# A two-layer graph network: inputs of the output stages and of the typed projection loaded one stage earlier, node rows stored by partition, word scatters spread differently, six pairs of step data held in layer 1

### What does this kernel compute?

```python
h = relu(layernorm(x))
# layer 0: attention over the edges of each destination
enh = h + 0.1 * query_emb
Q, K, V = enh @ Wq + bq, enh @ Wk + bk, enh @ Wv + bv
scores = (Q[dst] * (K[src] + 0.2 * rel_w[edge_type_64])).sum(-1) / 8     # per head
w = softmax of scores over the edges of one dst
agg = segment_sum(w * V[src], dst)
msgs = where(deg > 0, agg, V)
x = x + layernorm(msgs @ Wo + bo + h) * gamma + beta
h = relu(layernorm(x))
# layer 1: weights by node type, softmax over the edges of one (dst, relation)
k, q, v = typed_linear(h, Wk1, bk1), typed_linear(h, Wq1, bq1), typed_linear(h, Wv1, bv1)
k_rel, v_rel = k @ rel_att[r], v @ rel_msg[r]                            # for 6 relations
att = (q[dst] * k_rel[et6, src]).sum(-1) * rel_pri[et6] / 8
t = mean over the relations present of segment_sum(softmax(att) * v_rel[et6, src])
out = typed_linear(t, Wa, ba) * alpha + h * (1 - alpha)                  # alpha = sigmoid(skip)[type]
x = x + where(has_msg, layernorm(out) * ln_g[type] + ln_b[type], h)
```

### What was edited?

Four tensors of node rows now lie in DRAM as [partition, tile, feature], a new one (`xd`) among them, which the projection of layer 0 writes as a copy of x. The loads of output 0 are issued in merge 0, those of the typed projection in output 0, and those of output 1 in merge 1; the values of kv0 and the joined rows, which the merges themselves change, are still loaded in the output stages, the first five tiles one by one. In output 1 SyncE issues the joined rows in place of ScalarE. Word scatters: one for four steps in place of eight in both edge stages' code (55 in stage 0, from 27), 14 in merge 0 (from 28), 3 for each tile in output 0 (from 2); the typed projection sends the rest (248, from 287). The ring of step data of layer 1 has six places in place of three. The making of the type rows moves to the end of output 0, and the turns of VectorE there are unrolled. The diff, cut to its core:

```diff
-        self.hd = dram("hd", [N, D], FP)
-        self.x1d = dram("x1d", [N, D], FP)
-        self.h1d = dram("h1d", [N, D], FP)
+        self.xd, self.hd, self.x1d, self.h1d = [dram(name, [P, NT, D], FP) for name in ("xd", "hd", "x1d", "h1d")]
...
-        hdt = g.hd.rearrange("(t p) d -> p t d", p=P)
...
+            sp.dma_start(g.xd[:, :, :], g.X1[:, :, :]).then_inc(h_stored, 16)
             for i in range(NIT):
                 sp.wait_ge(h_ready, i * NU + NU)
-                sp.dma_start(hdt[:, bass.ds(i * NU, NU), :],
+                sp.dma_start(g.hd[:, i * NU:i * NU + NU, :],
...
+METAR1 = 6
...
+        ring = METAR if layer == 0 else METAR1
...
-        meta = sb("meta", [128, METAR, 2, MW], BF)
+        meta = sb("meta", [128, ring, 2, MW], BF)
...
-                if j % 8 == 7:
+                if j % 4 == 3:
                     g.send_words(nc, 1)
...
-                if p >= METAR:
-                    sp.wait_ge(hot_ready, p - METAR + 1)
+                if p >= ring:
+                    sp.wait_ge(hot_ready, p - ring + 1)
...
+            load_ahead(sp)
...
-                g.send_words(nc, 28)
+                g.send_words(nc, 14)
...
+class Output0Inputs:
+
+
+    def __init__(self, ctx, nc, g):
+        sb = lambda name, shape, dt: sbuf(ctx, nc, "o_" + name, shape, dt)
+        sem = semaphores(ctx, nc, "oi_")
+        self.Wt = sb("W", [128, 2, D], FP)
+        self.bob, self.gab, self.beb = sb("bo", [P, D], FP), sb("gamma", [P, D], FP), sb("beta", [P, D], FP)
+        free = g.Qs[:, :, :, :].rearrange("p t s d -> p (t s d)")
+        self.type_rows = free[:, 0:2 * N].bitcast(I32)
+        self.v0 = free[0:P, 2 * N:2 * N + 2 * NT * D].bitcast(FP).rearrange("p (t d) -> p t d", d=D)
+        self.loaded = sem("loaded")
+        self.types_loaded = sem("types_loaded")
+        self.node_loaded = [sem(f"node_loaded{i}") for i in range(NIT)]
+
+    def load(self, sp, g, Wo, bo, gamma, beta, node_type):
+        sp.dma_start(self.Wt[:, :, :], Wo.rearrange("(c k) n -> k c n", c=2)).then_inc(self.loaded, 16)
+        for to, vec in ((self.bob, bo), (self.gab, gamma), (self.beb, beta)):
+            sp.dma_start(to[:, :], row_bc(vec, P)).then_inc(self.loaded, 16)
+        for i in range(NIT):
+            rows = slice(i * NU, (i + 1) * NU)
+            for to, at in ((g.X1, g.xd), (g.Hn, g.hd)):
+                sp.dma_start(to[:, rows, :], at[:, rows, :]).then_inc(self.node_loaded[i], 16)
+        sp.dma_start(self.type_rows, row_bc(node_type, 128)).then_inc(self.types_loaded, 16)
...
+class TypedInputs:
+
+
+    def __init__(self, ctx, nc):
+        sb = lambda name, shape, dt: sbuf(ctx, nc, "t_" + name, shape, dt)
+        sem = semaphores(ctx, nc, "ti_")
+        self.Wt = sb("W", [128, D // 128, NTY, 3 * D], FP)
+        self.bt = sb("b", [TROWS, 3 * D], FP)
+        self.R = sb("R", [128, 2, H // 2, NR * DK], FP)
+        self.pri = sb("pri", [128, H // 2, NR], FP)
+        self.loaded = sem("loaded")
+        self.bias_loaded = sem("bias_loaded")
+        self.rel_loaded = sem("rel_loaded")
+
+    def load(self, sp, Wk, bk, Wq, bq, Wv, bv, rel_att, rel_msg, rel_pri):
...
+class Output1Inputs:
+
+
+    def __init__(self, ctx, nc):
+        sb = lambda name, shape, dt: sbuf(ctx, nc, "f_" + name, shape, dt)
+        sem = semaphores(ctx, nc, "fi_")
+        self.Wt = sb("W", [128, D // 128, NTY, D], FP)
+        self.by_type = sb("by_type", [TROWS, 3 * D + 1], FP)
+        self.loaded = sem("loaded")
+        self.w_loaded = sem("w_loaded")
+        self.node_loaded = [sem(f"node_loaded{i}") for i in range(NIT)]
+
+    def load(self, sp, g, Wa, ba, skip, ln_g, ln_b):
+        load_three_times(sp, self.by_type[:, 3 * D:3 * D + 1], skip.rearrange("(n a) -> n a", a=1), self.loaded)
+        for n, vec in enumerate((ba, ln_g, ln_b)):
+            load_three_times(sp, self.by_type[:, n * D:(n + 1) * D], vec, self.loaded)
+        for n in range(NTY):
+            sp.dma_start(self.Wt[:, :, n, :], Wa[n].rearrange("(c k) n -> k c n", c=D // 128)).then_inc(self.w_loaded, 16)
+        for i in range(NIT):
+            rows = slice(i * NU, (i + 1) * NU)
+            for to, at in ((g.X1, g.x1d), (g.Hn, g.h1d)):
+                sp.dma_start(to[:, rows, :], at[:, rows, :]).then_inc(self.node_loaded[i], 16)
...
-            sp.dma_start(Wt[:, :, :], Wo.rearrange("(c k) n -> k c n", c=2)).then_inc(loaded, 16)
-            for dst_, vec in ((bob, bo), (gab, gamma), (beb, beta)):
-                sp.dma_start(dst_[:, :], row_bc(vec, P)).then_inc(loaded, 16)
-            sp.dma_start(types, row_bc(node_type, 128)).then_inc(types_loaded, 16)
-
-            def load(i, first):
-                if not first:
-                    sp.wait_ge(msg_ready, i * NU)
-                sp.dma_start(v0[:, :, :], v0t[:, bass.ds(i * NU, NU), D:2 * D]).then_inc(v_loaded, 16)
-                for to, rows in ((X2, xt), (H2, ht)):
-                    sp.dma_start(to[:, bass.ds(i * NU * D, NU * D)].rearrange("p (t d) -> p t d", d=D),
-                                 rows[:, bass.ds(i * NU, NU), :]).then_inc(node_loaded, 16)
-                sp.wait_ge(node_loaded, 32 * i + 32)
+            for u in range(NU):
+                sp.dma_start(v0[:, u:u + 1, :], v0t[:, u:u + 1, D:2 * D]).then_inc(v_first[u], 16)
+            for i in range(1, NIT):
+                rows = slice(i * NU, (i + 1) * NU)
+                sp.dma_start(v0[:, rows, :], v0t[:, rows, D:2 * D]).then_inc(v_loaded[i], 16)
+            load_ahead(sp)
...
-                sp.dma_start(x1t[:, bass.ds(i * NU, NU), :], X2[:, cols].rearrange("p (t d) -> p t d", d=D)) \
+                sp.dma_start(g.x1d[:, bass.ds(i * NU, NU), :], X2[:, cols].rearrange("p (t d) -> p t d", d=D)) \
                     .then_inc(x1_stored, 16)
                 sp.wait_ge(h_ready, i * NU + NU)
-                sp.dma_start(h1t[:, bass.ds(i * NU, NU), :], H2[:, cols].rearrange("p (t d) -> p t d", d=D)) \
+                sp.dma_start(g.h1d[:, bass.ds(i * NU, NU), :], H2[:, cols].rearrange("p (t d) -> p t d", d=D)) \
...
-                    g.send_words(nc, 2)
+                    g.send_words(nc, 3)
...
-            turn(0, 0)
-            turn(1, 1)
-            with dve.Fori(2, NIT - 1) as i:
-                turn(i, None)
-            turn(NIT - 1, NIT - 1)
+            for i in range(NIT):
+                turn(i, i)
             normalise(NIT - 1, False)
-
-
-def typed_project_phase(nc, g, ty, Wk, bk, Wq, bq, Wv, bv, rel_att, rel_msg, rel_pri):
+            types_ready()
...
-            for n, (W, b) in enumerate(((Wq, bq), (Wk, bk), (Wv, bv))):
-                for c in range(KC):
-                    sp.dma_start(Wt[:, c, :, n * D:(n + 1) * D], W[:, c * 128:(c + 1) * 128, :].rearrange("t k n -> k t n")) \
...
-            pe.wait_ge(loaded, 16 * 3 * KC)
-            pe.wait_ge(bias_ready, 1)
...
             turn_input(0)
+            pe.wait_ge(loaded, 16 * 3 * KC)
+            pe.wait_ge(bias_ready, 1)
...
-            load_three_times(sp, gate, skip.rearrange("(n a) -> n a", a=1), loaded)
-            for n, vec in enumerate((ba, ln_g, ln_b)):
-                load_three_times(sp, by_type[:, n * D:(n + 1) * D], vec, loaded)
-            for n in range(NTY):
-                sp.dma_start(Wt[:, :, n, :], Wa[n].rearrange("(c k) n -> k c n", c=KC)).then_inc(w_loaded, 16)
-
-            for i in range(NIT):
+            for u in range(NU):
+                sp.dma_start(joint[:, u:u + 1, :], jt[:, u:u + 1, :]).then_inc(joint_first[u], 16)
+            for i in range(1, NIT):
                 rows = slice(i * NU, (i + 1) * NU)
-                for to, at in ((g.X1, x1t), (g.Hn, h1t)):
-                    sp.dma_start(to[:, rows, :], at[:, rows, :]).then_inc(node_loaded[i], 16)
+                sp.dma_start(joint[:, rows, :], jt[:, rows, :]).then_inc(joint_loaded[i], 16)
...
-                rows = slice(i * NU, (i + 1) * NU)
-                pool.wait_ge(joint_loaded[i], 16)
-                nc.gpsimd.tensor_tensor(g.acc[:, rows, 0:SUMW], g.acc[:, rows, 0:SUMW], joint[:, rows, :], ALU.add) \
-                    .then_inc(joint_added, 1)
+                if i > 0:
+                    pool.wait_ge(joint_loaded[i], 16)
+                for u in range(NU):
+                    k = i * NU + u
+                    if i == 0:
+                        pool.wait_ge(joint_first[u], 16)
+                    nc.gpsimd.tensor_tensor(g.acc[:, k, 0:SUMW], g.acc[:, k, 0:SUMW], joint[:, k, :], ALU.add) \
+                        .then_inc(joint_added, 1)
...
-            for i in range(NIT):
-                rows = slice(i * NU, (i + 1) * NU)
-                act.dma_start(joint[:, rows, :], jt[:, rows, :]).then_inc(joint_loaded[i], 16)
...
-        merge_phase(nc, g, 0, g.kv0)
         ty = Types(ctx, nc)
         with ExitStack() as nodes:
             g.node_tensors(nodes, nc, "1")
-            layer0_output_phase(nc, g, ty, x, Wo, bo, gamma, beta, node_type)
```

(81 more changed lines are left out.)

30 lines of the change are left out of this document (10 added, 20 removed).

### What did one profiled run look like?

How to read it: one execution, slowest core, us unless ns; L and a number is a source line. 1 busy time by engine, 2 the same in 40 slices (tenths; PEclk the granted TensorE clock), 3 DMA queues, 4 the chain that set the end, 5 groups by cost and what they waited for, 6 DMA issues and landing times. The chain is left out here.

```text
span 2452.6 us, 34462 instructions
## 1 busy us (share of the span) xinstructions
PE 1570.0 (64%) x7665; PEld 1015.4 (41%) x7665; DVE 1691.9 (69%) x3752; ACT 1230.3 (50%) x4349; POOL 1403.1 (57%) x1506
## 2 busy tenths in 40 slices
PE   0076787788777773221799994067777777772575
PEld 0043455555555552210455552044444454541353
DVE  4665999999999993354233331479898888983365
ACT  0032487777887781011122221039888888991121
POOL 0024776667666635373777767277777777731144
PEclk9998799989999986565899997569999999996687
DMA  3124999999999950323233332389998999952310
GB/s 105 44 87 151 233 233 200 206 226 223 225 216 203 216 129 19 113 81 119 81 121 122 121 124 101 100 235 227 227 216 218 212 216 217 229 121 54 115 42 32
DMA packets 207968, 377.74 MB, mean 154 GB/s; under 512 B 52845, under 2 KB 129596, under 8 KB 204527
## 3 DMA queue, kind: packets, MB, share of 16 engines
q0 software_dynamic: 83936, 233.00, 41.6%
q1 hardware_dynamic: 117564, 136.19, 18.1%
q10 hardware_dynamic: 6280, 6.41, 0.8%
HBM read 310.87 MB, written 65.41 MB: 153 GB/s over the span
## 5 line engine op out<-in xcount | busy, mean ns | idle before, releaser
L1174 POOL DMA_INDIRECT g_kv<-kv,idx x880 | 870.7, 989 | 385.1 <-issue 237.5
L1236 ACT ACTIVATE g_kv<-g_kv,g_W 128x64 f32<-128x64 f32 x3408 | 864.5, 334 | 117.6 <-DVE g_W L1461 107.7
L1328 PE MATMUL g_psA<-g_kv,g_hota 128*127 128x257 f32 x1760 | 506.4, 414 | 49.0 <-DVE g_hota L1400 23.7
L1287 PE MATMUL g_psQ<-Qs,g_hot 125*128 x2640 | 416.5, 297 | 175.3 <-DVE g_kv L1383 129.9
L144 POOL DMA_INDIRECT moved<-word_cols,to_cols x392 | 383.1, 977 | 157.0 <-issue 127.0
L1287 PEld LDWEIGHTS g_psQ<-Qs,g_hot 125*128 125x128 bf16 x2640 | 245.2, 103 | 307.8 <-issue 248.9
L1328 PEld LDWEIGHTS g_psA<-g_kv,g_hota 128*127 128x127 f32 x1760 | 323.6, 205 | 118.4 <-issue 41.4
L1383 DVE TENSOR_TENSOR g_kv<-g_kv,g_psQ 128x512 f32<-128x512 f32 x440 | 298.4, 678 | 22.9 <-DMA g_kv<-kv,idx 19.8
L1388 DVE TENSOR_REDUCE g_S<-g_kv 128x8 f32<-128x512 f32 x440 | 298.3, 678 | 1.1
L2054 PE MATMUL t_psM<-t_W,t_hm 128*125 128x384 f32 x600 | 209.6, 500 | 0.0
L1409 DVE TENSOR_TENSOR acc<-acc,g_psA 127x257 f32 x440 | 181.8, 413 | 30.7 <-ACT g_ends L1255 25.1
(11 more groups left out here) (336 smaller groups left out, 1766.2 us busy)
## 6 DMA issues: line engine op xcount, KB each, us to landing
g_meta<-meta SPq DMA_DIRECT2D x330, 128.0 KB
kv<-acc SPq DMA_DIRECT2D x25, 1500.0 KB
g_kv<-kv,idx POOLq DMA_INDIRECT x880
sums<-g_ends SPq DMA_DIRECT2D x440, 2.0 KB
moved<-word_cols,to_cols POOLq DMA_INDIRECT x392
kv<-p_qkv SPq DMA_DIRECT2D x25, 250.0 KB
joint<-y_zero SPq DMA_DIRECT2D x1, 3137.2 KB
f_joint<-joint ACTq DMA_DIRECT2D x5, 627.4 KB
```

The lines of the kernel that those rows point to most:

```text
L1174: nc.gpsimd.indirect_dma_start(out=kv[:, j % KVRING, f, 0:2 * D], out_offset=None, in_=table[0:rows_in, :], in_offset=bass.IndirectOffsetO ...
L1236: ins = nc.scalar.activation(rows, rows, ACT.Copy, scale=W[:, (j // G) % 2, f, h, j % G:j % G + 1])
L1287: ins = nc.tensor.matmul(psQ[j % 2][:, f * D:(f + 1) * D], hot[0:P, (j // 2) % HOTP, j % 2, f * 128:f * 128 + 128], Q2[:, bass.ds(t * (3 * ...
L1328: ins = nc.tensor.matmul(psA[j % SUMS][0:PE_ROWS, 0:SUMW], hota[:, j % HOTA, f, :], kv[:, j % KVRING, f, D:D + SUMW], start=(f == 0), stop ...
```

### How fast was the old version?

| what | value |
|---|---|
| median of three runs | 2464.93 us |
| the profiled execution, its own time | 2454.35 us |
| its span in the profile | 2452.6 us |
| busy: PE / DVE / ACT / POOL | 1570.0 / 1691.9 / 1230.3 / 1403.1 us |
| bytes moved by DMA, mean rate | 377.74 MB, 154 GB/s |
| busy in 400 to 500 us (edge stage 0): DVE / POOL, DMA share | 98.08 / 66.08 us, 0.98 |
| busy in 1300 to 1400 us (typed projection): PE / POOL | 98.91 / 72.94 us |
| busy in 1700 to 1900 us (edge stage 1): DVE / ACT / POOL, DMA share | 177.51 / 177.40 / 149.11 us, 0.92 |

### What was predicted before the run?

Between edge stages, load latency at each barrier and GpSimd's serial word scatters were taken as the bound. Terms: -70 (first output, typed projection, regrouping) - 35 - 12 + 12 = -105 us, giving 2360 us, range 2328 to 2396.

### Did it help?

Run time went down by 2.4%.

The changed kernel takes 2405.83 us (median of 10 runs, 2396.86 to 2413.99) against 2464.94 us (10 runs, 2451.08 to 2477.02): ratio 0.9763, 95% interval 0.9736 to 0.979. By that ratio it takes 58.4 us less. It is faster, by a little over half of the forecast. The profiled execution has a time of 2414.41 us and a span of 2412.6 us, 40.0 us under the span before.

A forecast was written before the change was run, and what follows sets the result against it.

The forecast's parts named there:

- Output 0: First tile of output 0: rows issued during the merge should end most of a 36.88 us GpSimd wait, some 28 us saved.
- Fewer words ahead of the merge's scatters: Merge 0: with fewer word scatters queued on GpSimd before the merge's own scatters, about 9 us more saved.
- A third word per tile: Output 0: a third word scatter per tile costs about four steps in each of five turns, 20 x 1.3 = +26 us.
- The typed projection: Its first product came after 47.08 us of idle ScalarE; with weights already loaded, some 36 us of that go.
- The last words before the regrouping: VectorE idles 43.75 us before the regrouping; with 39 fewer words in the typed stage, 23 us go, a store drain stays.
- Output 1: ScalarE issues joined rows for 33.33 us, its first activation at 2293.80; SyncE issuing them instead frees it, about -35 us.
- Step data: Edge stage 1: waits for step data are 33.7 us, but ScalarE and DMA are nearly as full as VectorE, so only -12.
- Edge stage 0: Cost of 28 more word scatters in the already full edge stage 0: +4 us.
- Early loads that share DMA with the merges: Merges: loads issued early share DMA with the merges' own work, a cost of +8 us.
- The forecast's other side: Full-price words (+36), output turns 26 longer, early loads gaining nothing, only the words' earlier end left: about 2490 us; no separate chance.

### Why the forecast had the direction right and the size wrong

The kernel got 58.4 us faster; 105 us were forecast. The main cause of the shortfall is that SyncE's queue was filled with all the node rows, and the type rows, before the merges ended. With only the first turn's rows loaded ahead, and the others issued behind the first values, the kernel took 2370.5 us, 0.9602 of the kernel before: 40 ± 11 us less than the change as made, and inside the range that had been forecast.

The gain that was measured is carried by other parts of the change than early loading. Taken out one at a time, node rows by partition were worth 20 ± 15 us, joined rows issued by SyncE tile by tile 16 ± 12 us, and six places for step data 15 ± 11 us. All loading ahead together was worth 7 ± 12 us and the new spread of the words 5 ± 13 us, neither separated from nothing. The parts add up to 63 us against 58.4; with these uncertainties, and parts that act on the same waits, that they nearly meet is not evidence.

Step by step, by one pair of traces unless said otherwise:

- Output 0: the forecast had 28 us off it, as the first tile would no longer wait for its rows. This step failed. The first y (the first tile of msgs @ Wo + bo + h) came 43.3 us after the merge's last scatter, and 38.7 before. The node rows were there, but the stage opened late because SyncE was still issuing (15.3 us after the last scatter, 6.3 before), and the values, which can't be loaded ahead, stood behind the backlog: 20.14 us to issue five small transfers. With the backlog gone the same stretch took 13.5 us, so 25 of the 28 us were to be had.
- Fewer words ahead of the merge's scatters, -9: the stretch to the last scatter fell by 9.6 us. It bought nothing by itself, since the end of the stage was then set by SyncE's issuing: with the words put back to their old places in the changed kernel, it took 54.2 us from the first merging product to the first y, against 53.5.
- A third word per tile, +26: with two words in the changed kernel the turns took 107.6 us and with three 126.9, so it cost 19.3 us. The turns grew by only 10.5 us against the kernel before (116.4), as the rest of the change took 8.8 us off them.
- The typed projection, -36: measured -20.3 from the last y to the first product. This step failed too: the 47.08 us of idle ScalarE had been taken as a load latency; they also held the last turn's tail, the stores and the barrier. The weights themselves brought 12.4 us (17.6 us from the stage's opening to its first product, now 5.2), and the stage opened 7.7 us sooner after the last relu (10.4 us for 18.1). The stores begin at 1055.2 us and not at 1104.2, as SyncE has no loads of later turns to wait for.
- The last words before the regrouping, -23: measured -21.8, with VectorE's idle time down from 43.75 to 21.91 us. What is left is the drain of the table's stores: with every engine idle the DMA still moved 128 to 135 GB/s from 1500 to 1515 us. This term was right, and yet the whole new spread was worth only 5 ± 13 us, since output 0 and edge stage 0 pay for it.
- Output 1, -35: measured -9.3 to the end, and this step failed as well. The forecast took 2293.80 us for ScalarE's first activation there; that was the first aggregate, and the first activation came at 2285.28, behind 33.33 us of issuing. SyncE did free it (2231.22 us, with the opening of the stage), but now the joined rows were late, by the cause of output 0: SyncE took 18.08 us to issue the first five tiles of them behind node rows, and opened the stage 14.0 us after the last scatter and not 4.0. With the first turn alone ahead the aggregate came 13.6 us after the last scatter, where it took 45.9 before and 41.1 in the change.
- Step data, -12: 10 us by eight traces and 15 ± 11 us by times. The mechanism was right; the 33.7 us of waits vanished, and 19 us of them came back as longer waits of VectorE for sums that ScalarE copies (20.2 to 38.9 us).
- Edge stage 0, +4: 727.6 and 732.4 us in the two traces with the old spread, 735.3 to 742.7 in the six with the new one, so about +8.
- Early loads that share DMA with the merges, +8: this cost was sized as shared bandwidth, and it was the backlog of one queue. From 940 to 990 us the DMA engines were busy for a share of only 0.36 at 126 GB/s, while SyncE stood in its issues. The forecast's other side, a time of about 2490 us, did name a delay of the first value loads, but only together with words at full price and a slower kernel; the delay came without the rest. (Its terms add up to 2465 + 36 + 26 - 23 = 2504 us; 2492 only with the 12 us of step data, which it left out.)

One thing the waits do not show is how slow that queue is. Where SyncE's transfers of 125 partitions run alone, the DMA share stands near 0.32, or five of sixteen engines' time: 0.31 to 0.32 at 128 to 135 GB/s from 1500 to 1515 us in the changed kernel, against 0.98 at 210 GB/s from 400 to 500 us in the kernel before, when GpSimd gathers. The node rows drain at that pace too (640,000 bytes in 5.2 us are 123 GB/s), so a low mean share did not mean that the queue had room. No run here changes the number of partitions, so why the share stops there stays open.

The Trainium skill, "DMA: Bandwidth & Descriptors", section "Queues, rings and completion order", says that on each DMA engine the descriptors of a ring are consumed in ring order. The trace agrees: values issued behind node rows on SyncE ended a wait of VectorE of 22.91 us, and one of 3.13 us when little stood ahead of them. The same page, section "Issuing engines are not separate DMA queues", says that initiating DMAs from several engines only saves the sequencer's time, "which is usually small relative to the DMA itself". Here it was not small: ScalarE's five issues took 33.33 us before and 36.69 us when they were put back, which made the kernel 16 ± 12 us slower.

### What carries over to other kernels?

A load moved ahead was free here only where the queue was empty again when the next stage issued what it can't have early: load what the first turn needs, then the data that must be fresh, then the rest. Read the issue times of DMAs in the timeline: where the same transfer takes 0.5 us to issue at first and 5 us later, the queue is full, and the engine that issues, the stage's end and everything behind it wait for that. Work on a serial engine that is spread differently has to be priced in each stage that receives it, and an idle time next to a barrier is not all load latency.

### What did the runs show of the hardware that was not expected?

- A transfer of 625 KB in pieces of 5 KB per partition took 0.48 to 1.78 us to issue for the first four and 4.84 to 5.55 us for the next six in the changed kernel's merge 0; in rows of 1 KB it took 5.58 to 6.28 us from the second on. After the first few the issue ran at the pace at which the queue drained, at a DMA share far from full (0.36 at 126 GB/s from 940 to 990 us).
- The same store of x into DRAM, 3.1 MB in the projection, left the start of edge stage 0 where it was in five of six traces in 25 KB per partition (226.1 to 226.8 us, once 230.5, against 226.4 without the store), and in rows of 1 KB it came at 237.6 us.
- Edge stage 0 differed by up to 7.4 us between executions of the same code for it (735.3 to 742.7), and one pair of traces gave 40.0 us of gain where the medians gave 59.1.
